# One array for the small inputs, a later start for GpSimd's first sums, two reorderings around a cast and the last sum

## The diff under test

Six things are edited. The biases, cond and W3 become one DRAM array `small` and one SBUF tile: ScalarE's queue loads the first part (biases, cond and the first quarter of W3), SyncE's queue the rest of W3, behind the first tile of x. The code buffer of unit 2 now lies over that tile, so its load waits for the gate's matmuls. GpSimd's sums of unit 0 wait for the low halves of x1p. VectorE's low half of the larger part of the wide table is done inside unit 0, and the load of the residual moves from unit 0 to unit 1. At unit 14, ScalarE empties two z tiles before the last cast of x, and the other two ahead of the cast of the plain weights. The last sum into `res` is done in two halves, which are stored by SyncE's and by ScalarE's queue.

```diff
-        raw_w3 = sb("raw_w3", [P, KD, KC, P], F32, "x2", 8192)
-        raw_cond = sb("raw_cond", [P, KC, BATCH], F32, "x2", 12288)
+        small_in = sb("small_in", [P, small.shape[1]], F32, "bias")
+        raw_cond = small_in[:, COLUMNS:COLUMNS + KC * BATCH].rearrange("p (k b) -> p k b", k=KC)
+        raw_w3 = small_in[:, COLUMNS + KC * BATCH:].rearrange("p (m k c) -> p m k c", m=KD, k=KC)
+        first_columns = COLUMNS + KC * BATCH + KC * P
...
 # SyncE
             def load_codes(u):
+                if u == 2:
+                    sp.wait_ge(gate_ready, KD)
...
-            sp.dma_start(raw_w3[:, 0], w3[:, 0]).then_inc(cond_loaded, 16)
             load_x(0, 0)
-            sp.dma_start(raw_w3[:, 1:KD], w3[:, 1:KD]).then_inc(w3_loaded, 16)
+            sp.dma_start(small_in[:, first_columns:], small[:, first_columns:]).then_inc(w3_loaded, 16)
...
-                if u == 0:
+                if u == 1:
                     sp.wait_ge(tab_split, 3)
                     load_res(0)
...
                     sp.wait_ge(res_done, 4 * down_no(s, 3, dd) + t + 1)
-                    sp.dma_start(out[s, :, dd + 2 * a, j * T:(j + 1) * T], res[:, dd + 2 * a, j, :]).then_inc(out_stored, 16)
+                    width = T // 2 if (dd, t) == (1, 3) else T
+                    sp.dma_start(out[s, :, dd + 2 * a, j * T:j * T + width], res[:, dd + 2 * a, j, 0:width]).then_inc(out_stored, 16)
 # ScalarE
-            act.dma_start(raw_cond[:], cond[:]).then_inc(cond_loaded, 16)
+            act.dma_start(small_in[:, 0:first_columns], small[:, 0:first_columns]).then_inc(small_loaded, 16)
             for k in range(KD):
                 act.dma_start(raw_w2[:, k, :], w2[:, k, :]).then_inc(w2_raw[k], 16)
-                if k == 0:
-                    act.dma_start(bias[:, 0:biases.shape[1]], biases[:]).then_inc(bias_loaded, 16)
-            act.wait_ge(bias_loaded, 16)
+            act.wait_ge(small_loaded, 16)
...
                 if u == 14:
-                    for t in range(KD, 2 * KD):
+                    for t in range(KD, 2 * KD - 1):
                         x_high(1, t)
+                    z_tile(1, 0, 0, 64 % RING6)
+                    z_tile(1, 0, 1, 65 % RING6)
+                    x_high(1, 2 * KD - 1)
+                    z_tile(1, 0, 2, 66 % RING6)
+                    z_tile(1, 0, 3, 67 % RING6)
                     plain_high(15)
-                    for m in range(KD):
-                        z_tile(1, 0, m, (64 + m) % RING6)
...
+            act.wait_ge(res_done, 4 * (down_no(SBS - 1, 3, 1) + 1) + 1)
+            act.dma_start(out[SBS - 1, :, 1, T // 2:T], res[:, 1, 0, T // 2:T]).then_inc(out_stored, 16)
 # GpSimd
                 pool.wait_ge(whole_done, 2 * u + 2)
+                if u == 0:
+                    pool.wait_ge(x1p_split, KD)
 # VectorE
             x1p_low(1, 2)
-            wide_low(slice(T, NH * P), 3)
...
                 evacuate(u, 1)
+                if u == 0:
+                    wide_low(slice(T, NH * P), 3)
...
-            add_res(*before, BP)
+            to, from_bank = res[:, 1, 0, :], ps[4 * (before[1] % 2) + BP]
+            dve.wait_ge(prod[M7], chain_no(SBS - 1, LAST[-1]) + 1)
+            for half in (slice(0, T // 2), slice(T // 2, T)):
+                dve.tensor_tensor(to[:, half], from_bank[:, half], to[:, half], ALU.add).then_inc(res_done, 1)
 # TensorE
-            pe.wait_ge(cond_loaded, 32)
+            pe.wait_ge(small_loaded, 16)
```

More of the change, by code:

```diff
@@ L28, with adaln_ffn @@
 BA, BB, BP, BQ = range(4)
-def adaln_ffn(nc, x, cond, w3, w2, biases, codes, scales, tables, out):
+def adaln_ffn(nc, x, small, w2, codes, scales, tables, out):
     SBS, _, KD, _ = x.shape
-    KC, BATCH = cond.shape[1], cond.shape[2]
-    D = KD * P
+    D, BATCH = KD * P, SBS * 2 * T // 64
+    COLUMNS = 16 + 3 * KD + 4
+    KC = (small.shape[1] - COLUMNS) // (BATCH + D)
     NP, NH, SEQ = 8, 16, 64
@@ L91, in adaln_ffn @@
                            ("xm_hi", 8192), ("s4", 2048), ("c21", 2048), ("gate", 2 * 4 * KD * BATCH),
-                           ("sums", 4 * 2 * 8 * PER), ("bias", 4 * (biases.shape[1] + 4)), ("codes2", 4096)]:
+                           ("sums", 4 * 2 * 8 * PER), ("bias", 4 * COLUMNS), ("codes2", 4096 + 512)]:
             place[name] = at
@@ L124, in adaln_ffn @@
         gated = sb("gated", [P, 8, PER], F32, "sums", 4 * 8 * PER)
-        bias = sb("bias", [P, biases.shape[1] + 4], F32, "bias")
+        small_in = sb("small_in", [P, small.shape[1]], F32, "bias")
+        bias = small_in[:, 0:COLUMNS]
         b_up, b_down = bias[:, 0:NH], bias[:, NH:NH + KD]
@@ L164, in sem @@
             return ctx.enter_context(nc.semaphore(name))
-        cond_loaded, bias_loaded, tables_loaded = sem("cond_loaded"), sem("bias_loaded"), sem("tables_loaded")
+        small_loaded, tables_loaded = sem("small_loaded"), sem("tables_loaded")
         rest_loaded = sem("rest_loaded")
@@ L388, in _ @@
                     sp.wait_ge(res_done, 4 * down_no(s, 3, dd) + t + 1)
-                    sp.dma_start(out[s, :, dd + 2 * a, j * T:(j + 1) * T], res[:, dd + 2 * a, j, :]).then_inc(out_stored, 16)
-            sp.wait_ge(out_stored, 64 * (SBS - 1) + 128)
+                    width = T // 2 if (dd, t) == (1, 3) else T
+                    sp.dma_start(out[s, :, dd + 2 * a, j * T:j * T + width], res[:, dd + 2 * a, j, 0:width]).then_inc(out_stored, 16)
+            sp.wait_ge(out_stored, 64 * (SBS - 1) + 128 + 16)
         @block.scalar
@@ L999, in _ @@
             dequantize(1)
-            dve.wait_ge(bias_loaded, 16)
+            dve.wait_ge(small_loaded, 16)
             dve.scalar_tensor_tensor(out=b_c22, in0=b_down[:, 2:4], scalar=2.0, in1=b_down[:, 0:2], op0=ALU.mult,
@@ L1379 @@
         "x": a["x"].reshape(blocks, 2 * T, kd, P).transpose(0, 3, 2, 1),
-        "cond": tiles(a["cond_1024"].T),
-        "w3": tiles(a["cond_W3"]).reshape(P, -1, kd, P).transpose(0, 2, 1, 3),
+        "small": np.concatenate([
+            *(column(a[n]) for n in ("ffn_b_up", "ffn_b_down", "cond_b2", "cond_b3")), np.zeros((P, 4), np.float32),
+            tiles(a["cond_1024"].T).reshape(P, -1),
+            tiles(a["cond_W3"]).reshape(P, -1, kd, P).transpose(0, 2, 1, 3).reshape(P, -1)], 1),
         "w2": tiles(a["cond_W2"]),
-        "biases": np.concatenate([column(a[n]) for n in ("ffn_b_up", "ffn_b_down", "cond_b2", "cond_b3")], 1),
         "codes": codes,
```

## The computation

```
q     = relu(cond @ W3 + b3)                          # 64 x 512, the gate
v     = (64 * x + sum of x over the 64 rows) * q
z     = relu(v @ W2 + b2)                             # 4096 x 512
w_up, w_down = (4-bit codes - 7.5) * scale per 64     # 2048 x 512, 512 x 2048
y1    = z @ w_up.T + b_up + z @ A_up @ B_up           # rank 16
y2    = relu(y1) @ w_down.T + b_down + relu(y1) @ A_down @ B_down
out   = x + y2
```

## Baseline

| | |
|---|---|
| time, median of 3 runs | 750.98 us (750.44 to 751.84) |
| the profiled execution: its time / its span | 750.74 / 748.8 us |
| TensorE (PE) busy | 734.6 us, 98% |
| VectorE (DVE) busy | 554.4 us, 74% |
| ScalarE (ACT) busy | 420.7 us, 56% |
| GpSimd (POOL) busy | 78.6 us, 11%, all in superblock 0 |
| DMA, mean over the span | 227 GB/s |
| granted TensorE clock | 1.0 of full speed |

### One profiled run, no edit

One profiled execution on the slowest core, in us unless ns is written; L12 is line 12 of the kernel. 1 busy time (PEld: TensorE's weight loads), 2 busy tenths in 40 slices (PEclk: granted clock), 3 DMA queues, 4 the chain that ended last, 5 costly groups with the idle time before them and its releaser, 6 DMA issues. The chain is left out here.

```text
span 748.8 us, 9579 instructions
## 1 busy us (share of the span) xinstructions
PE 734.6 (98%) x3248; PEld 607.3 (81%) x3248; DVE 554.4 (74%) x726; ACT 420.7 (56%) x727; POOL 78.6 (11%) x68
## 2 busy tenths in 40 slices
PE   6999999999999999999999999999999999999998
PEld 5778888888878888888888888888888888888886
DVE  5998667878958497768767787767776977757596
ACT  5954384765643475858556275666656353534540
POOL 0255433242520000000000000000000000000000
PEclk9999999999999999999999999999999999999999
DMA  9979969888455896665507897656515696666663
GB/s 273 315 259 285 348 183 288 271 261 270 147 183 186 318 356 225 229 184 185 189 9 260 278 392 227 225 197 196 183 57 189 220 377 229 191 192 192 196 197 126
DMA packets 92386, 170.19 MB, mean 227 GB/s; under 512 B 8563, under 2 KB 25203, under 8 KB 91827
## 3 DMA queue, kind: packets, MB, share of 16 engines
q1 hardware_dynamic: 91474, 168.46, 68.4%
q10 hardware_dynamic: 864, 1.13, 0.6%
HBM read 129.71 MB, written 40.89 MB: 228 GB/s over the span
## 5 line engine op out<-in xcount | busy, mean ns | idle before, releaser
L1165 PE MATMUL ps<-x_hi,ring 128*128 128x512 f32 x672 | 261.6, 389 | 0.2
L1167 PE MATMUL ps<-x_hi,ring 128*128 128x512 f32 x672 | 261.4, 389 | 0.0
L1166 PE MATMUL ps<-x_lo,ring 128*128 128x512 f32 x672 | 261.4, 389 | 0.0
L1165 PEld LDWEIGHTS ps<-x_hi,ring 128*128 128x128 f32 x672 | 126.1, 188 | 27.4 <-ACT ps L519 1.0
L1167 PEld LDWEIGHTS ps<-x_hi,ring 128*128 128x128 f32 x672 | 126.1, 188 | 26.2
L1166 PEld LDWEIGHTS ps<-x_lo,ring 128*128 128x128 f32 x672 | 126.1, 188 | 26.0
L402 ACT ACTIVATE xt<-xt,gated,gate_n 128x64 f32<-128x64 f32 x216 | 75.2, 435 | 34.9 <-DVE gated L764 34.9
L511 ACT ACTIVATE f<-ps,bias 128x512 f32<-128x512 f32 x96 | 64.9, 691 | 41.6 <-PE ps L1167 41.6
L955 DVE TENSOR_TENSOR x_lo<-x_sum,x_hi 128x512 fp32r<-128x512 f32 (+1 forms) x96 | 76.7, 819 | 4.2 <-ACT x_hi L549 3.4
L876 DVE TENSOR_TENSOR ps<-s,ps 128x512 f32<-128x512 f32 x48 | 33.3, 694 | 49.5 <-PE ps L1167 49.2
L913 DVE TENSOR_TENSOR res<-ps,res 128x512 f32<-128x512 f32 x72 | 48.3, 687 | 20.5 <-PE ps L1167 20.2
(11 more groups left out here) (86 smaller groups left out, 1013.5 us busy)
## 6 DMA issues: line engine op xcount, KB each, us to landing
ring<-made_w SPq DMA_DIRECT2D x336, 256.0 KB, 3.8
made_w<-made SPq DMA_DIRECT2D x16, 1280.0 KB, 6.0
xt<-in_x SPq DMA_DIRECT2D x32, 256.0 KB, 6.1
code<-in_codes SPq DMA_DIRECT2D x16, 512.0 KB, 8.5
scale<-made_s SPq DMA_DIRECT2D x16, 512.0 KB, 8.1
res<-in_x SPq DMA_DIRECT2D x4, 2048.0 KB, 9.7
made_w<-plain SPq DMA_DIRECT2D x64, 128.0 KB, 6.4
out<-res SPq DMA_DIRECT2D x12, 512.0 KB, 5.9
```

What stands on the lines that cost most here:

```text
L1165: pe.matmul(dest, w_hi, a_hi, start=start, stop=False, skip_group_check=True)
L1166: pe.matmul(dest, w_hi, a_lo, start=False, stop=False, skip_group_check=True)
L1167: return pe.matmul(dest, w_lo, a_hi, start=False, stop=stop, skip_group_check=True)
```

## A guess before measuring

TensorE, busy 98% of the span, was taken as the bound, so only its waits, start and end could give time: 0.7 + 1.8 + 0.8 + 0.4 = 3.7 us, so 750.98 - 3.7 = 747.3 us, range 745.6 to 749.4 us.

## Timing with the edit

The edit hardly moved the run time (-0.34%).

The changed kernel takes 748.57 us (median of 8 executions; one of them took 4151.82 us and is left out of the comparison, the other seven took 747.93 to 749.33 us with a median of 748.32). The kernel before takes 751.04 us in the same runs (750.44 to 751.84). The ratio is 0.9966, 95% interval 0.9955 to 0.9977: 2.5 us faster, where 3.7 us were forecast; the time is inside the forecast's range. The profiled execution took 747.93 us.

The account below looks back on a forecast made before the run.

Parts of the forecast that it names:

- the largest term of the forecast: At unit 0, holding GpSimd back and moving the wide table's low half: 2.2 us gained, 1.8 us net.
- The start: Waits for W3: issuing its larger part one transfer earlier and taking the biases off the queues gives 0.7 us.
- Unit 0: Waits for plain weights and x1p_lo: 2.2 us gained, 0.4 us taken back for GpSimd's later sums, 1.8 us net.
- a small further help: At unit 0, moving the wide table's low half out of the way, counted within the 2.2 us.
- a thin margin for GpSimd's later sums: After unit 0, GpSimd's sums and what waits for them come later while TensorE comes earlier: 0.4 us taken back.
- The forecast's way to the other side: Units 1 to 3: later sums and residual load stall TensorE 1 to 2 us each, near 753 us; slower: 0.03.
- Unit 14: Relieving two z tiles before the cast ahead of them removes a 0.9 us wait; given 0.8 us.
- The end: Last sum and store in two halves on two queues overlap and halve the last transfer: 0.4 us.

## Review

### Why the prediction was right in its direction and too high in its size

The measured outcome is 2.5 us faster (ratio 0.9966). Its main cause is what the one array and the reordered z tiles took out of TensorE's waits; the largest term of the forecast, the hold of GpSimd at unit 0, brought nothing that can be measured. With the hold, the later residual load and the moved low half of the wide table all put back, the kernel took 748.41 us (ratio 0.9961, 0.9949 to 0.9973), as fast as with them. With the one array alone it took 750.04 us, ratio 0.9981 (0.9972 to 0.9990), or 1.4 us. The z tiles and the halved sum, the difference of those two kernels, are 1.5 us, give or take 1.1 us. 1.4 + 1.5 = 2.9 us, against 2.5 us for the whole change with its interval of 0.8 us either way.

That the forecast of 3.7 us came as near as it did is in part luck: in the traces the start was 0.8 us and unit 14 0.45 us better than forecast, unit 0 was 2.0 us and the end 0.25 us worse.

- **The start, forecast as 0.7 us from issuing W3's larger part one transfer earlier and taking the biases off the queues: right in kind, half the size.** The first product with W2 starts 1.46 us earlier in the changed kernel (9.20 against 10.66 us), and 1.35 to 1.86 us earlier in the five other kernels that share the one array. The earlier issue is 0.45 us of it; the rest is a faster landing, whose cause isn't settled. With the biases merely moved behind W2 in the kernel before, W3 landed 1.2 us later.
- **Unit 0, forecast as 2.2 us gained and 0.4 us taken back: this is the step that failed, and it failed in what is taken back.** The gain itself came, and was 2.6 us: without GpSimd beside it VectorE's subtraction of 1024 columns took 1.22 instead of 1.75 us and the two ahead of it 2.35 instead of 3.45 us, both waits of TensorE vanished, and its lead over the kernel before went from 1.48 to 4.11 us. It is the hold's: with the hold alone taken away, both waits were back and the lead in unit 1 was 1.42 us. The moved low half of the wide table, forecast as a small further help, showed none: with it put back, unit 0 started at 34.19 instead of 34.29 us. The Trainium skill's page "SBUF — State Buffer", section "Who interferes with whom", says that a VectorE instruction with two SBUF inputs contends with a GpSimd instruction that reads SBUF; by that rule, the trace agrees (1.75 against 1.22 us). But the forecast saw only a thin margin for GpSimd's later sums (they started 6.7 us later) and guessed 0.4 us. In fact 2.8 us went until superblock 1. The way: the code load of unit 3 waits for the sums and was issued at 45.94 instead of 39.72 us, the DMA engines moved nothing between 42 and 46 us (143 GB/s before), the 2 MB residual had to go behind, at 52.36 us, and the stores of the plain weights behind it freed their buffers late. ScalarE's cast of unit 5's plain weights came at 86.51 us, where it came at 83.12 us with the edits at unit 0 put back. Behind it ScalarE no longer waited for TensorE (1.22 us before), and TensorE, which had led by 4 us, was held to a lead of 1.5 us.
- **That the place of the residual load is the cause is shown by moving it.** Put into the idle stretch at 41 us, with GpSimd still held back (for this the wide table's low half went back ahead of unit 0), the kernel took 747.08 us, ratio 0.9940 (0.9928 to 0.9953), wholly below the changed kernel's 0.9955 to 0.9977. The cast of unit 5's plain weights came at 83.08 us, and the lead of TensorE in unit 7 was 3.11 us, not 1.48. Had VectorE's work beside GpSimd been the limit, moving a load would have changed nothing.
- **The residual load's move to unit 1 was read as a side effect of the hold; it is what makes the hold bearable.** Put back to unit 0 with GpSimd held, the kernel took 754.85 us, ratio 1.0044, with one wait of 7.2 us at unit 2. The forecast's way to the other side, stalls of 1 to 2 us at each of units 1 to 3 and a time near 753 us, had the right carrier (a residual load ahead of weight stores), but it is one stall, and it comes only in this order of loads.
- **Unit 14, forecast as 0.8 us from two z tiles ahead of a cast: it gave 1.25 us** (lead from 1.27 to 2.52 us; from 1.45 to 2.70 us with the edits at unit 0 put back; from 0.70 to 0.71 us with the array alone, where the z tiles are not moved). The wait was listed with 0.9 us, but the start-to-start gap of the two matmuls around it was about 1.3 us where back-to-back ones have 0.23.
- **The end, forecast as 0.4 us from two halves on two queues: about 0.15 us.** From the start of the last sum to the end of the span it is 2.97 instead of 3.12 us. Two half sums take 0.76 us together instead of 0.69, and a store of 128 KB took 1.7 to 1.8 us from issue to landing where the one of 256 KB took 2.0 us: half the bytes saved only 0.2 to 0.3 us.

Together, in the profiled executions: 1.5 + 2.6 - 2.8 + 1.25 + 0.15 = 2.7 us, the difference of the spans.

### What to carry to other kernels

A gain early in a kernel is kept only if the engines and queues behind it also lead: before adding it to a sum, look for the next stretch where DMA runs full, and ask whether the work that its transfers release comes earlier too. Here it came no earlier than before, and the 2.6 us won at unit 0 were paid back by unit 7. When a wait is added to keep two engines apart, follow everything that counts on the held one, loads above all, and fill the idle transfer time that it opens; and compare leads at several marks of two traces, not only the lists of waits.

### What the runs showed of the hardware that was not expected

A transfer of 14 KB, issued at 3.93 us on ScalarE's queue behind the 1 MB of W2, landed at 13.8 us, 9.9 us later; issued at 1.66 us, behind one quarter of W2, it had landed 6.6 us after its issue. The Trainium skill's page "DMA: Bandwidth & Descriptors", section "Issuing engines are not separate DMA queues", says that transfers of all issuing engines run on the same 16 DMA engines and interleave; the trace agrees as far as it goes, since TensorE's start on W3's larger part, which SyncE's queue loads, also moved, from 8.08 to 9.27 us, when only ScalarE's order was changed.

With GpSimd held and the residual's 2 MB loaded in unit 0, TensorE stood still from about 57.5 to 64.7 us. Its granted clock was 0.84 between 58 and 62 us and 0.50, the level of 1.2 GHz, between 62 and 66 us, and it was back at 1.00 between 68 and 70 us. Its lead over the kernel before fell from -3.42 us at the start of unit 2 to -4.87 us at the low-rank tile in it, with no wait in between, so the lower clock cost some 1.4 us on top of the wait.

The slowing of VectorE and GpSimd beside each other goes both ways. GpSimd's sums of 256 columns took 0.73 us at their shortest and 1.7 us beside VectorE's subtractions, which then took 1.75 us instead of 1.22.
